# Loading the second half of Mv at the start of both batches, into the buffer of the swapped K

**Trace summary.** How to read it: one execution, slowest core, us unless ns; L and a number is a source line. 1 busy time by engine, 2 the same in 40 slices (tenths; PEclk the granted TensorE clock), 3 DMA queues, 4 the chain that set the end, 5 groups by cost and what they waited for, 6 DMA issues and landing times. The chain is left out here.

```text
span 2257.5 us, 35881 instructions; the slowest of 8 cores (2250.1 to 2257.5 us)
## 1 busy us (share of the span) xinstructions
PE 1907.5 (84%) x12864; PEld 1044.5 (46%) x12864; DVE 794.6 (35%) x1669; ACT 871.9 (39%) x1528; POOL 160.1 (7%) x138
## 2 busy tenths in 40 slices
PE   2967888887769996899975998888868999779997
PEld 1433566565435542444433446656644444344443
DVE  6123555656312212212126125566562211221212
ACT  2202888786422211311113138888854111141111
POOL 0011000100101001000020000011000000100001
PEclk8988899898789998899986988998988999989999
DMA  7287000000666503222024200000005220122201
GB/s 186 47 129 124 2 2 2 1 2 1 136 164 135 127 19 129 77 76 74 20 103 84 56 1 2 2 1 2 2 19 169 75 75 19 58 73 75 75 20 56
DMA packets 84552, 136.52 MB, mean 60 GB/s; under 512 B 29088, under 2 KB 33184, under 8 KB 84384
## 3 DMA queue, kind: packets, MB, share of 16 engines
q1 hardware_dynamic: 67744, 106.97, 15.5%
q0 software_dynamic: 16640, 27.27, 8.8%
HBM read 121.63 MB, written 35.65 MB: 70 GB/s over the span
## 5 line engine op out<-in xcount | busy, mean ns | idle before, releaser
L588 ACT ACTIVATE att<-S 128x1024 bf16<-128x1024 f32 x512 | 518.5, 1021 | 112.4 <-PE S L509 110.5
L860 PE MATMUL psG<-x2T,wgT 128*128 128x512 bf16 x1536 | 368.9, 384 | 18.0 <-ACT hT L880 18.0
L871 PE MATMUL psU<-x2T,wuT 128*128 128x512 bf16 x1536 | 362.8, 379 | 0.0
L912 PE MATMUL psD<-wdT,hT 128*128 128x512 bf16 x1536 | 332.2, 379 | 5.8 <-PEq L57 5.8
L883 DVE TENSOR_TENSOR hT<-hT,psU 128x512 bf16<-128x512 bf16 x192 | 132.1, 688 | 529.0 <-PE psU L871 511.7
L880 ACT ACTIVATE hT<-psG 128x512 bf16<-128x512 f32 x192 | 114.6, 597 | 490.7 <-PE psG L860 490.7
L470 PE MATMUL O<-v,att 128*128 128x128 bf16 x4096 | 285.0, 229 | 0.0
L470 PEld LDWEIGHTS O<-v,att 128*128 128x128 bf16 x4096 | 248.8, 103 | 48.4 <-issue 48.4
L860 PEld LDWEIGHTS psG<-x2T,wgT 128*128 128x128 bf16 x1536 | 150.8, 99 | 197.3 <-issue 25.4
L912 PEld LDWEIGHTS psD<-wdT,hT 128*128 128x128 bf16 x1536 | 150.0, 98 | 188.0 <-issue 7.7
L871 PEld LDWEIGHTS psU<-x2T,wuT 128*128 128x128 bf16 x1536 | 150.4, 98 | 181.7 <-issue 0.8
(11 more groups left out here) (86 smaller groups left out, 1098.6 us busy)
## 6 DMA issues: line engine op xcount, KB each, us to landing
wgT<-wgT_scratch SPq DMA_DIRECT2D x36, 512.0 KB, 3.5
wuT<-wuT_scratch SPq DMA_DIRECT2D x36, 512.0 KB, 4.5
x_sb<-x SPq DMA_DIRECT2D x8, 2048.0 KB, 12.4
out<-x_sb SPq DMA_DIRECT2D x32, 512.0 KB, 2.7
wdT<-wdT_scratch SPq DMA_DIRECT2D x2, 6144.0 KB, 37.3
xn_stage<-wd POOLq DMA_DIRECT2D x24, 256.0 KB, 5.3
wdT_scratch<-wks SPq DMA_DIRECT2D x24, 256.0 KB, 5.9
wgst<-wg POOLq DMA_DIRECT2D x24, 256.0 KB, 6.2
```

The source lines that it names most:

```text
L588: S.add("scalar", lambda sc, K=K, att_out=att_out, sl6=sl6, c=c: sc.activation(att_out, Sp[K % 2][:, :], AF.Exp, scale=0.125, accum_out=ac ...
L860: S.add("tensor", lambda tt, wsl=wsl, wcol=wcol, dt=dt, gsl=gsl, c2=c2: tt.matmul(psG[gsl][:, :], wgT_s[wsl][:, wcol + 128 * dt:wcol + 128 ...
L871: S.add("tensor", lambda tt, wsl=wsl, wcol=wcol, dt=dt, gsl=gsl, c2=c2: tt.matmul(psU[gsl][:, :], wuT_s[wsl][:, wcol + 128 * dt:wcol + 128 ...
L912: S.add("tensor", lambda tt, slot=slot, tau=tau, d2h=d2h, ht=ht, Sc=Sc: tt.matmul(psD[slot][tau][:, 512 * d2h:512 * (d2h + 1)], hT[:, 1024 ...
```

**Old kernel.**

| | before |
|---|---|
| time, median of 2 | 2263.57 us (2263.08 to 2264.06) |
| profiled execution: time, span of its slowest core | 2259.49 us, 2257.5 us |
| granted TensorE clock, mean of each die | 0.910, 0.912 |
| PE busy, share of the span | 1907.5 us (84%) |
| PE idle in the projection groups (L394), for a DMA | 12.1 us, once |
| first and last projection matmul, batch 0 | 58 to 211 us |
| first and last projection matmul, batch 1 | up to 1338 us |
| first score matmul, batch 0 and 1 | 213.6 us, 1339.1 us |

**Computes.**

```python
def _L0_attn_ref(x, Mq, Mk, Mv):            # x: layernormed, [B, 2048, 1024]
    q = (x @ Mq).reshape(B, H, C, K)        # H = 8, K = 64
    k = (x @ Mk).reshape(B, H, C, K)
    v = (x @ Mv).reshape(B, H, C, V)        # Mv: [1024, 1024], V = 128
    scores = jnp.einsum('bhqk,bhck->bhqc', q, k).reshape(B * H, C, C)
    att = jax.nn.softmax(scores / jnp.sqrt(jnp.float32(K)), axis=1)
    att4 = att.reshape(B, C, H, C)
    out = jnp.einsum('bqhc,bhcd->bqhd', att4, v)
    return out.reshape(B, C, H * V)
...
x = x + _layernorm(_L0_attn_ref(_layernorm(x), Mq, Mk, Mv))
x = x + _layernorm(_L0_ffn_ref(_layernorm(x), w_gate, w_up, w_down))
```

**Modification.** The second half of Mv is loaded right after Mk at the start of both batches, into the first half of `kTs`, and the v groups read it there. The copies that fill this part of `kTs` (i1 = 0 and 1) are issued after the last v group's matmuls, at the end of the sync queue's program for the block. The copies for i1 = 2 and 3 stay where they were.

```diff
         wk_ld = S.add("gpsimd", lambda g: g.dma_start(dst_k, src_k), inc=q_wk, amt=16)
-        wv1_early = None
-        if b == 1:
-            dstv1 = bass.AP(wks_sb, 0, [[4096, 128], [1024, 4], [1, 1024]])
-            srcv1 = bass.AP(mv_hbm.tensor, 4 * 128 * D,
-                            [[D, 128], [128 * D, 4], [1, D]])
-            wv1_early = S.add("gpsimd", lambda g, dstv1=dstv1, srcv1=srcv1: g.dma_start(
-                dstv1, srcv1), inc=q_wv1, amt=16)
+        dstv1 = bass.AP(kTs, 0, [[8192, 128], [1024, 4], [1, 1024]])
+        srcv1 = bass.AP(mv_hbm.tensor, 4 * 128 * D,
+                        [[D, 128], [128 * D, 4], [1, D]])
+        wv1_early = S.add("gpsimd", lambda g, dstv1=dstv1, srcv1=srcv1: g.dma_start(
+            dstv1, srcv1), inc=q_wv1, amt=16)
...
             if kind == "k" and i1 == 0 and i2 == 0:
-                wv_lds = []
-                halves = (2 if b == 0 else 1)
-                for half in range(halves):
-                    dstv = bass.AP(w_pg[half], 0, [[4096, 128], [1024, 4], [1, 1024]])
-                    srcv = bass.AP(mv_hbm.tensor, half * 4 * 128 * D,
-                                   [[D, 128], [128 * D, 4], [1, D]])
-                    wv_lds.append(S.add(
-                        "gpsimd", lambda g, dstv=dstv, srcv=srcv: g.dma_start(dstv, srcv),
-                        waits=[(s_proj, proj_base + 16 * (half + 1))],
-                        inc=(q_wv if half == 0 else q_wv1), amt=16))
-                if b == 1:
-                    wv_lds.append(wv1_early)
+                dstv = bass.AP(w_pg[0], 0, [[4096, 128], [1024, 4], [1, 1024]])
+                srcv = bass.AP(mv_hbm.tensor, 0, [[D, 128], [128 * D, 4], [1, D]])
+                wv_lds = [S.add(
+                    "gpsimd", lambda g, dstv=dstv, srcv=srcv: g.dma_start(dstv, srcv),
+                    waits=[(s_proj, proj_base + 16)], inc=q_wv, amt=16),
+                    wv1_early]
...
-                    wslot = w_pg[dt // 4] if (b == 0 or dt < 4) else wks_sb
+                    wslot = w_pg[0] if dt < 4 else kTs
...
-            if kind == "k" and i2 == 3:
+            if kind == "k" and i2 == 3 and i1 >= 2:
...
         wd_tick(1.0)
+        for i1 in range(2):
+            S.add("sync", lambda s, i1=i1: s.dma_start(
+                kTs[0:64, 2048 * i1:2048 * (i1 + 1)],
+                kT[64:128, 2048 * i1:2048 * (i1 + 1)]),
+                waits=[(s_proj, proj_base + 64)] if i1 == 0 else [], inc=q_ksw, amt=16)
+            S.add("sync", lambda s, i1=i1: s.dma_start(
+                kTs[64:128, 2048 * i1:2048 * (i1 + 1)],
+                kT[0:64, 2048 * i1:2048 * (i1 + 1)]),
+                inc=q_ksw, amt=16)
```

**Forecast.** It took TensorE to set the pace in the projections at the head of each batch. A removed wait of 12.1 us less 2.3 and 2.5 us gave 7.3 us less, from 2263.6 to about 2256.5 us, range 2251 to 2262.

**After the run.** Change in run time: -0.34%.

| | before | after |
|---|---|---|
| time, median (13 and 14 runs) | 2262.18 us | 2255.02 us |
| ratio after / before | | 0.9966, 95% interval 0.9956 to 0.9976 |
| profiled execution: span of its slowest core | 2257.5 us | 2252.7 us |
| the same, median of the 8 cores | 2256.4 us | 2249.0 us |

The kernel became 0.34% faster, which is 7.7 us (5.4 to 10.0 us).

The account below looks back on a forecast made before the run.

Parts of the forecast that it names:

- The price: Handover from projections to attention: four late copies delay the second exponential, 2.3 us in batch 1, 2.5 us in batch 0.
- The forecast total: Whole kernel: 7.3 us less, from 2263.6 to about 2256.5 us; 0.97 that it stays within 2%.
- The mechanism: Projections: batch 0's wait for the second half of Mv goes; in both batches attention waits for four later copies.
- both terms: 12.1 us gained at Mv's second half in batch 0, against 2.3 and 2.5 us paid before the second exponential.
- The gain: Batch 0, between k and v groups: TensorE's 12.09 us of idle for the second half of Mv disappears.
- the early load would queue behind Mk: Start of the batch: the half of Mv queues behind Mk on the same queue, delaying neither x nor Mk.
- The danger it named: Start of the kernel: the 1 MB load pushes x back, part of the opposite case that ends at 2266 us.
- the landing: End of projections: one copy lands in 3.8 us (median), all four about 5.5 us after the first issue.
- the issuing: End of projections, sync queue: each of the four copies takes 0.58 us to issue, one after another.
- this hold: End of the projection block: the copies' issue on sync also holds it up, in the case of 7 us per batch.
- the ways to be wrong: Opposite case: copies land in 9.7 us, issue holds the block's end, x is pushed back; 7 us per batch, 2266 us.

**Why the prediction was right, and where its terms were off.**

**What made the kernel faster.** Before, batch 0 asked for the second half of Mv only when the k groups were done, and TensorE stood still for 10.1 to 12.3 us, depending on the core, in the middle of the projections. With that half loaded at the start, the time from the first v matmul to the first wd transpose fell from 16.9 to 3.45 us (medians of the cores). The price is the four copies that swap K's halves into `kTs`, now issued behind the last v matmul. With the early load and without these late copies the kernel took 0.9939 of the time before (0.9922 to 0.9955), 13.8 us less; with the late copies alone it took 1.0025 (1.0014 to 1.0037), 5.6 us more; the whole change gave 0.9966 (0.9956 to 0.9976), 7.7 us less. The cause of the outcome is this sum: the wait with its tail, removed once, less the late copies, paid twice.

**The forecast total was right**: 2256.5 us, 7.3 us less, where 7.7 us less were measured. The mechanism was right too, a wait removed in one batch and a later landing paid in both. That the total came so near is partly luck: both terms were too small, by 1 us and by 1 to 2 us, and the errors nearly cancelled.

**The gain, said to be 12.1 us, was about 13.** The prediction counted the idle of the slowest core, 12.1 us, and not its tail. The median of the cores was 11.1 us. In the idle the granted clock fell to half, and the twelve matmuls behind it took 4.8 us at 0.50 and 0.55; at 1.00, after the change, twelve take 2.6 us. Wait and tail make 11.1 + 2.2 = 13.3 us. Over the profiles of all kernels with the late load (two) and with the early one (five) this head of the v groups took 16.9 and 16.2 us against 3.45 us in every one, so 12.7 to 13.5 us. The Trainium skill, in "TensorE: Matmul & The Clock Gate", part 1, says that the clock depends on how busy the engine has lately been and that idle TensorE goes to half rate; the trace agrees, with 0.62 over the idle stretch and 0.50 right after it.

**No load was pushed back.** The prediction held that the early load would queue behind Mk and delay neither x nor Mk. The first statistics on x began at 14.57 us before and 14.56 after, the first v matmul at 114.53 and 114.72. The danger it named, that 1 MB more at the start pushes x back, did not come about.

**The price, said to be 2.3 us in batch 1 and 2.5 in batch 0, was 3.8 and 3.3** for the second exponential, the one that the prediction counted (3.4 and 2.9 for the third). The term that was mis-sized is the landing. The prediction let the last of the four copies land 5.5 us after the first one's issue. TensorE's second score group, which waits for it, started 6.8 us after that issue in batch 1 (1328.30 to 1335.07 on core 0) and 7.3 us in batch 0 (202.11 to 209.43). In batch 1 these 1.3 us are most of the miss of 1.5. Little of it comes from the issuing: the fourth copy went out 1.8 us after the first in batch 1 and 2.3 us in batch 0, where 1.74 were assumed. The rest is the landing of the fourth copy itself, which took 4.8 and 4.9 us where the prediction used the median of copies issued in pairs, 3.8 us. Why four in a row land more slowly wasn't tried.

The Trainium skill, in "DMA: Bandwidth & Descriptors", anatomy of one DMA, gives a DMA a fixed cost of about 2.0 us on the GpSimd path, mostly for the receipt of the last write. These copies are issued by sync; the shortest landing of one in the changed kernel's trace is 3.0 us for 256 KB, which is compatible with such a cost but doesn't separate it.

**A second chain was left out of the sum.** The prediction let the attention's first score group run as before. But the four copies are issued by sync inside the projection block, and the engines wait for each other at its end. So TensorE started its first score group 3.7 us after its last work in batch 1, in place of 1.1 us, and ScalarE's table load (1.28 us), which comes only when that group's result is there, moved with it. With the copies issued in the next block the first score group came back to 1.1 us, which shows the hold; the second group then waited 6.1 us for the landing. The prediction had named this hold among the ways to be wrong, but not priced it in. In the changed kernel it is hidden behind the landing, which ends 0.8 us (batch 1) to 1.1 us (batch 0) later. In the run in which the second group waited for the first two late copies only, the hold alone made the second exponential of batch 1 3.0 us late, which is also more than the 2.3 us of the forecast.

**Hold and landing lie side by side.** In that run the first group stayed at 3.7 us, and the third exponential came 0.4 us earlier in batch 1 and 0.7 in batch 0 (the second one 0.8 and 1.1). With the copies issued in the next block it came 1.1 us later in batch 1 and 0.1 in batch 0; there the first copy also goes out 0.9 and 0.4 us later than before. With both edits together it came 1.0 and 2.3 us earlier. Each chain hides most of what the other costs, so the gain from removing one of them alone comes out too small.

**What stays open.** From the first to the last wd transpose the cores took 75 to 84 us in all seven kernels, whatever was changed, with the DMA engines at a share of about 1.0 there (core 3 before and after). Which part of that comes from the loads of wd and which from its stores wasn't tried. It blurs a single profile by some 2 us: the median of the cores was 80.1 us in the changed kernel's profile and 77.6 to 78.1 us in those of the four experiments that keep the early load. For the three kernels in which the wait for the copies or their place was altered there is only one comparable time each (2252.3, 2254.5 and 2247.0 us), so what they show is the order of events in the traces and not a ratio.

**What to carry to other kernels.**

An operand that is only asked for when its buffer comes free can cost more than its wait: here the clock dropped during 11 us of idle, and the work behind it started at half speed, which added 2 us. A buffer that is written late anyway can hold such an operand early, but what was moved behind the last matmul must be priced at the end of its block: count the time to issue it, if the engines meet there, beside the time until it lands. Take the time to land from copies issued in the same number and close together, not from pairs. Where two such chains end close to each other, removing one of them shows next to nothing; cut both before judging either.

**What the runs showed of the hardware that was not expected.**

- Four copies issued one after another on the sync queue took 0.46, 0.60, 0.63 and 1.02 us to issue in batch 1, and 0.55, 0.58, 1.00 and 1.00 us in batch 0; copies issued in pairs before took 0.46 and 0.58 us. In all five kernels with the four late copies the first took 0.46 to 0.55 us to issue and the fourth 0.8 to 1.1 us.
- After the handover to the attention the granted clock is at half for 20 to 27 us, before and after the change, though TensorE is busy for 6.4 to 7.9 of 8 us in the stretches from 1336 us on. Core 3 of the changed kernel, in the columns of the stretches above:

```profile
1328.00:1336.00 8.00, 2.25 (x12) 1.19 (x12) 0.00 (x0) 2.98 (x4) 0.00 (x0) 0.68 0.53 132
1336.00:1344.00 8.00, 6.43 (x27) 2.63 (x25) 3.23 (x9) 7.03 (x13) 0.00 (x0) 0.50 0.00 0
1344.00:1352.00 8.00, 6.38 (x26) 2.67 (x26) 3.39 (x10) 7.10 (x15) 0.00 (x0) 0.50 0.00 0
1352.00:1360.00 8.00, 7.91 (x70) 5.85 (x69) 3.07 (x8) 5.40 (x11) 0.00 (x0) 0.61 0.01 2
```

- The longer gap made this stretch longer. In the median of the cores the clock was at half for 23.9 us in batch 0 and 20.5 in batch 1 before, for 27.3 us in both after the change and with the late copies alone, and for 23.9 and 20.5 us again with the early load alone. It cost next to nothing. ScalarE, with its exponentials, is busy for 7.03 and 7.10 of 8 us there, and the exponentials lose no ground: the second one is 3.3 and 3.8 us late (batches 0 and 1), the 200th 3.1 and 3.7 us (in batch 1 it is up to 4.5 us in between).
